# Attention with the scores made a second time, keys on the partitions, instead of transposing P

**Profile.** The page is one execution under the profiler, slowest core; times in us unless marked ns, Lnnn a source line. Parts: engine busy times, 40 slices in busy tenths (PEclk is TensorE's granted clock), DMA queues, the critical chain, the costliest instruction groups (busy, mean ns, idle before and its releaser), DMA issues.

```text
span 2810.0 us, 41969 instructions
## 1 busy us (share of the span) xinstructions
PE 2772.4 (99%) x14906; PEld 2206.4 (79%) x14906; DVE 1625.6 (58%) x2489; ACT 1371.0 (49%) x2594; POOL 485.1 (17%) x602
## 2 busy tenths in 40 slices
PE   8999999999999999999999999999999999999998
PEld 6777777777776888888888888888877777777775
DVE  5866866866867443434343434344666666666666
ACT  5866866866867343534343443434333333333331
POOL 2111211211211030302021211212120220220200
PEclk9999999999999999999999999999999999999999
DMA  5333323323334310101010101031210010010001
GB/s 176 92 81 101 84 76 99 99 77 84 97 85 150 112 53 0 53 0 52 0 52 0 52 0 52 8 133 46 68 38 16 30 46 16 31 46 16 31 31 45
DMA packets 52350, 163.40 MB, mean 58 GB/s; under 512 B 8672, under 2 KB 8672, under 8 KB 42592
## 3 DMA queue, kind: packets, MB, share of 16 engines
q1 hardware_dynamic: 52192, 161.26, 18.7%
HBM read 85.73 MB, written 25.17 MB: 39 GB/s over the span
## 4 chain that ended last, share of the span: by engine, by line
PE 95%; ACT 2%; DVE 1%; issue 1%; DMA 0%; SPq 0%; ACTq 0%; DVEq 0%
PE bank L745 50%; PE bank L771 12%; PE bank L456 7%; PE bank L378 5%; PE bank L487 4%; PE bank L910 4%; PE bank L433 4%; PE bank L393 3%; PE bank L537 3%; ACT P L449 1%; PE bank L277 1%; PE bank L497 1%; PE bank L1232 1%; PE bank L227 0%; DMA bo<-outb 0%
## 5 line engine op out<-in xcount | busy, mean ns | idle before, releaser
L745 PE MATMUL bank<-h,up 128*128 128x512 f32 x6144 | 1431.4, 391 | 0.7 <-issue 0.7
L745 PEld LDWEIGHTS bank<-h,up 128*128 128x128 f32 x6144 | 1149.9, 188 | 241.0 <-issue 1.4
L449 ACT ACTIVATE P<-bank,negmax 128x512 f32<-128x512 f32 x512 | 352.7, 691 | 108.4 <-DVE negmax L438 102.4
L762 ACT ACTIVATE act<-bank 128x512 f32<-128x512 f32 x256 | 153.2, 598 | 491.0 <-PE bank L745 343.0
L438 DVE TENSOR_REDUCE negmax<-bank 128x1 f32<-128x512 f32 x512 | 341.1, 682 | 83.4 <-PE bank L433 83.4
L771 PE MATMUL bank<-hidden,dn 128*128 128x512 f32 x1536 | 367.6, 389 | 0.0
L801 DVE TENSOR_TENSOR prod<-bank,act 128x512 f32<-128x512 f32 x128 | 88.5, 692 | 472.2 <-PE bank L745 472.2
L771 PEld LDWEIGHTS bank<-hidden,dn 128*128 128x128 f32 x1536 | 288.3, 188 | 59.8
L456 PE MATMUL bank<-ident,P 128*128 128x128 f32 x2048 | 309.7, 274 | 10.8 <-ACT ss L316 5.7
L456 PEld LDWEIGHTS bank<-ident,P 128*128 128x128 f32 x2048 | 249.7, 141 | 80.9 <-issue 13.9
L975 ACT ACTIVATE act<-hid 128x512 f32<-128x512 f32 x128 | 81.0, 632 | 362.8 <-DVE hid L997 362.8
(11 more groups left out here) (116 smaller groups left out, 2718.4 us busy)
## 6 DMA issues: line engine op xcount, KB each, us to landing
QK<-stage SPq DMA_DIRECT2D x384, 128.0 KB, 2.4
xr<-x SPq DMA_DIRECT2D x24, 1024.0 KB, 4.8
xn<-x SPq DMA_DIRECT2D x23, 1024.0 KB, 4.9
x<-xr SPq DMA_DIRECT2D x16, 1024.0 KB, 3.9
rawB<-wB SPq DMA_DIRECT2D x16, 768.0 KB, 6.0
rawC<-wC SPq DMA_DIRECT2D x16, 512.0 KB, 3.6
out<-xr SPq DMA_DIRECT2D x7, 1024.0 KB, 3.9
rawD<-wD SPq DMA_DIRECT2D x8, 512.0 KB, 5.8
```

The source lines that it names most:

```text
L449: act_.activation(P[:, n % 4], bank[S_BANK[n % 3]][:, :], ACT.Exp, bias=negmax[:, n:n + 1], accum_out=sums[:, n // UN % 2, c:c + 1]).then_ ...
L745: mm = pe.matmul(bank[to][:, :], up[:, p, a, D * half + 128 * kt:D * half + 128 * kt + 128], h[:, par, c, kt], start=(k == 0), stop=(k == 11))
L762: act_.activation(act[:, p], bank[G_BANK][:, :], func).then_inc(s_act, 1)
```

**Old kernel.**

| | us |
|---|---|
| median of 3 runs (lowest, highest) | 2812.47 (2810.56, 2812.7) |
| the profiled execution, its time | 2811.8 |
| the profiled execution, its span | 2810.0 |
| attention stage, 0 to 934 us: PE busy | 910.04 |
| attention stage: DVE busy | 640.92 |
| attention stage: ACT busy | 654.52 |
| the period of one attention tile, 599.84 to 708.53 | 108.69 |
| in that period: PE, DVE, ACT busy | 107.74, 75.68, 78.30 |

**Computes.**

```python
def _attention(x, W_q, W_k, W_v, W_o):          # x: 8 x 512 x 512, float32
    scale = sqrt(N_HEADS / dm)
    q = split(x @ W_q.T); k = split(x @ W_k.T); v = split(x @ W_v.T)
    attn = softmax(scale * einsum('bnqd,bnkd->bnqk', q, k), axis=-1)
    o = einsum('bnqk,bnkd->bnqd', attn, v)
    return o.transpose(0, 2, 1, 3).reshape(b, l, dm) @ W_o.T

x = x + a_alpha * _attention(_ada_rmsnorm(x, t, gamma, beta), W_q, W_k, W_v, W_o)
x = x + f_alpha * _swiglu(_ada_rmsnorm(x, ...), ...)     # SwiGLU, 512 -> 2048 -> 512
# second layer: RMS norm, gated up projection, quantized down projection
```

**Patch.** P is no longer transposed. The scores of an "octet" (4 heads, 256 queries, 8 units; 8 octets a tile) are still made with queries on the partitions, two octets' slots ahead, but only the maximum is taken from them. The eight columns of negative maxima are transposed by TensorE into a row form, split in two parts by ScalarE and VectorE, and four small transfers put them as rows 96 and 97 of the stacked Q, against which K has rows of ones. A second matmul with K as the stationary operand then makes scores minus maximum with the keys on the partitions, ScalarE's exp writes `PT` directly (no row sums), and the sums over the keys are made by TensorE: ones (128x32) times each of the four key blocks, 16 more float32 matmuls an octet of the same shape as those of `values`. One group has its reciprocal taken over 128x512 values. The shifted scores read `QK` as long as an octet is worked on, so the stacking transfers of a group now wait for them. The transposes of P, their copies, `Rb`/`Rx` and the transposes of the sums are gone; scores have two banks instead of three; the next tile's norm is divided between GpSimd, ScalarE and VectorE; the loops over the tiles are unrolled on TensorE, SP and GpSimd.

In `scores`, `take_shared` picks one of two banks in turn and waits for the reader of the entry two before. `stack_job(k // 2)` is called at odd k, behind `rows_place` of octet k + 1.

```diff
+MODS_AT = ((1, 5), (2, 1), (3, 0), (3, 7))
+HI_AT = ((3, 3), (3, 4), (3, 5), (4, 0))
+LO_AT = ((3, 5), (3, 6), (4, 0), (4, 1))
+PROJECT = (2, 2, 2, 2, 2, 1, 0, 1, 2, 2, 2, 2, 2, 2, 0, 0)
+def score_of(k, r):
+    return (k + 1, 4 + r) if r < 4 else (k + 2, r - 4)
...
+        def scores(pe, b, n, j):
+            o = OCT * b + n
+            to = take_shared(pe, b, ("score", n, j))
+            i, u = place_of(o)
+            if o % 2 == 0 and j == 0:
+                pe.wait_ge(s_stk[i], STACK * (o // 4 + 1))
+            hh, qt = j // 2, j % 2
+            pe.matmul(to[:, :], QK[0:96, i, 0, hh, 256 * u + 128 * qt:256 * u + 128 * qt + 128],
+                      QK[0:96, i, 1, hh], start=True, stop=True).then_inc(s_S, 1)
+        def rows(pe, b, n):
+            pe.wait_ge(s_nm, 8 * o + 8)
+            pe.transpose(to[0:8, 0:128], negmax[:, c:c + 8], ident[:, :]).then_inc(s_mt, 1)
+        def rows_place(sp, b, n):
+            sp.wait_ge(s_ml, o + 1)
+            for a in range(2):
+                for qt in range(2):
+                    sp.dma_start(QK[96 + a:97 + a, i, 0, :, c:c + 128].bitcast(F),
+                                 mrow[4 * qt:4 * qt + 4, a].bitcast(F)).then_inc(s_mr, 16)
+        def shifted(pe, b, k, r):
+            if r == 0:
+                pe.wait_ge(s_mr, ROWS * (o + 1))
+            at_least(pe, s_exp, 8 * o + r - 1)
+            for t in range(2):
+                mm = pe.matmul(bank[E_BANK[r % 2]][:, 256 * t:256 * t + 256],
+                               QK[:, i, 1, hh, 256 * half + 128 * t:256 * half + 128 * t + 128],
+                               QK[:, i, 0, hh, 256 * u:256 * u + 256], start=True, stop=True)
+        def probs(act_, b, k, r):
+            act_.activation(PT[k % 2][:, 2 * half:2 * half + 2, hh],
+                            bank[E_BANK[r % 2]][:, :].rearrange("p (t q) -> p t q", t=2), ACT.Exp)
-        def transpose(pe, b, n):
-        def evacuate(eng, b, n):
-        def sums_to_features(pe, jobs, b, g):
-        def group_recip(dve, b, g):
-        def group_repeat(dve, b, g):
-        def group_rx(act_, jobs, b, g):
...
+        def key_sums(pe, b, k):
+            pe.wait_ge(s_exp, 8 * o + 8)
+            for kt in range(4):
+                for hh in range(4):
+                    mm = pe.matmul(bank[SUM_BANK][32 * hh:32 * hh + 32, 256 * (k % 2):256 * (k % 2) + 256],
+                                   ones[:, 0:DH], PT[k % 2][:, kt, hh], start=(kt == 0), stop=(kt == 3))
+            mm.then_inc(s_sum, 1)
+        def group_norm(dve, b, g):
+            dve.wait_ge(s_sum, OCT * b + 2 * g + 2)
+            dve.reciprocal(Of[:, :], bank[SUM_BANK][:, :]).then_inc(s_rec, 1)
+            dve.wait_ge(s_PV, OCT * b + 2 * g + 2)
+            dve.tensor_tensor(Of[:, :], bank[PV_BANK][:, :], Of[:, :], ALU.mult).then_inc(s_of, 1)
...
         def pe_A(pe, b, last):
...
+            for k in range(OCT):
+                for r in range(8):
+                    shifted(pe, b, k, r)
+                    n, j = score_of(k, r)
+                    scores(pe, b, n, j)
+                    if r == 6 and k > 0:
+                        key_sums(pe, b, k - 1)
+                        values(pe, b, k - 1)
+                    project_pair(pe, jobs, b, k // 2, sum(PROJECT[:i]), sum(PROJECT[:i + 1]))
+                    if r == 4 and (k + 1 < OCT or not last):
+                        rows(pe, b, k + 1)
...
         def dve_A(dve, b, last):
...
+                        neg_max(dve, b, n, j)
+                    if r == 4 and (k + 1 < OCT or not last):
+                        rows_lo(dve, b, k + 1)
+                    if k % 2 == 1 and (k < 4 or not last) and r in (1, 6):
+                        g, which = k // 2, r // 6
+                        stage_lo(dve, jobs, b, g, which, 2 * (GR * b + g + 2) + which + 1)
+                    if r == 5 and k in (3, 5, 7): group_lo(dve, b, (k - 3) // 2)
+                    if r == 7 and k in (2, 4, 6): group_norm(dve, b, (k - 2) // 2)
...
+            def stack_job(g):        
+                sp.wait_ge(s_pjf[i], before + 1)
+                sp.wait_ge(s_E, 8 * (OCT * b + 2 * g + 2))
+                stack(sp, g)
```

More of the change, by code:

```diff
@@ L26 @@
 UN = 16
[L27 to L35, removed]
+OCT = 2 * GR
+ROWS = 4 * 16
 EPS = 1e-6
@@ L49, with shared_order @@
 JOBS_TILE = (["Q0", "Q1", "Q2", "Q3", "V0", "V2", "O0", "O2"],
-             ["K0", "R0", "K1", "R1", "K2", "R2", "K3", "R3", "V1", "V3", "O1", "O3"])
+             ["K0", "K1", "K2", "K3", "V1", "V3", "O1", "O3"])
 JOBS_LAST = (["Q0", "Q1", "O0", "O2"],
-             ["K0", "R0", "K1", "R1", "R2", "R3", "O1", "O3"])
-VALUE_PARTS = ((0, 0), (0, 0), (0, 0), (0, 0), (0, 4), (0, 0), (0, 0), (0, 0))
-PROJECT = (2, 2, 2, 2, 0, 2, 2, 0)
+             ["K0", "K1", "O1", "O3"])
+MODS_AT = ((1, 5), (2, 1), (3, 0), (3, 7))
[4 more added lines that the diff above has]
+    return (k + 1, 4 + r) if r < 4 else (k + 2, r - 4)
+def shared_order(last):
+    order = [("norm_sum", 0, 0)]
+    for k in range(OCT):
+        for r in range(8):
+            order.append(("score",) + score_of(k, r))
+            if r == 4:
+                order.append(("row", k + 1, 0))
+            if r == 6 and k == 0:
+                order.append(("norm_rows", 0, 0))
+    return [e for e in order if e[1] < OCT or not last]
+SHARED = [shared_order(False), shared_order(True)]
 def at_least(eng, semaphore, value):
@@ L87, in build @@
         wsum = place("wsum", [128, B], F, SM + 2112)
[L88 to L90 removed]
+        negmax = place("negmax", [128, 8 * OCT], F, SM + 2176)
         amax = place("amax", [128, 2, KT], F, SM + 2624)
@@ L180, in build @@
         s_exp = sem("s_exp")
-        s_T = sem("s_T")
-        s_evA = sem("s_evA")
-        s_evV = sem("s_evV")
+        s_mt = sem("s_mt")
+        s_mh = sem("s_mh")
+        s_ml = sem("s_ml")
+        s_mr = sem("s_mr")
+        s_E = sem("s_E")
+        s_sum = sem("s_sum")
         s_PV = sem("s_PV")
@@ L253, in first_squares_even @@
         def first_squares_even(act_):
-            for kt, to in ((0, ss), (2, Rx)):
+            for kt, to in ((0, ss), (2, sq2)):
                 piece_loaded(act_, kt)
@@ L419, in stack @@
                                  ).then_inc(s_stk[g % 2], 16)
[L422 to L434, removed]
@@ L472, in values, with place_of @@
[L472 to L484, removed]
+        def place_of(k):
+            return k // 2 % 2, k % 2
@@ new lines, in shared_at, with shared_bank, take_shared @@
+        def shared_at(b, entry):
+            return SHARED[b == B - 1].index(entry)
+        def shared_bank(b, entry):
+            return bank[S_BANK[shared_at(b, entry) % 2]]
+        def take_shared(pe, b, entry):
+            i, tile = shared_at(b, entry) - 2, b
+            if i < 0:
+                tile, i = b - 1, i + len(SHARED[0])
+            kind, n, j = SHARED[tile == B - 1][i]
+            if kind == "score":
+                at_least(pe, s_nm, 8 * (OCT * tile + n) + j + 1)
+            elif kind == "row":
+                at_least(pe, s_ml, OCT * tile + n + 1)
+            elif kind == "norm_sum":
+                pe.wait_ge(s_rc, 4 * (tile + 1) + 1)
+            else:
+                pe.wait_ge(s_nr, tile + 2)
+            return shared_bank(b, entry)
@@ new lines, in scores, with neg_max @@
+        def scores(pe, b, n, j):
[7 more added lines that the diff above has]
+                      QK[0:96, i, 1, hh], start=True, stop=True).then_inc(s_S, 1)
+        def neg_max(dve, b, n, j):
+            o = OCT * b + n
+            dve.wait_ge(s_S, 8 * o + j + 1)
+            c = 8 * (o % OCT) + 4 * (j % 2) + j // 2
+            dve.reduce_max(negmax[:, c:c + 1], shared_bank(b, ("score", n, j))[:, :], AX.X,
+                           negate=True).then_inc(s_nm, 1)
@@ new lines, in shifted @@
+        def shifted(pe, b, k, r):
+            o, (i, u) = OCT * b + k, place_of(k)
+            if r == 0:
+                pe.wait_ge(s_mr, ROWS * (o + 1))
+            at_least(pe, s_exp, 8 * o + r - 1)
+            half, hh = r // 4, r % 4
+            for t in range(2):
+                mm = pe.matmul(bank[E_BANK[r % 2]][:, 256 * t:256 * t + 256],
+                               QK[:, i, 1, hh, 256 * half + 128 * t:256 * half + 128 * t + 128],
+                               QK[:, i, 0, hh, 256 * u:256 * u + 256],
+                               start=True, stop=True)
+            mm.then_inc(s_E, 1)
@@ new lines, in probs, with values @@
+        def probs(act_, b, k, r):
+            o = OCT * b + k
+            act_.wait_ge(s_E, 8 * o + r + 1)
+            if r == 0:
+                at_least(act_, s_PV, o - 1)
+                at_least(act_, s_sum, o - 1)
+            half, hh = r // 4, r % 4
+            act_.activation(PT[k % 2][:, 2 * half:2 * half + 2, hh],
+                            bank[E_BANK[r % 2]][:, :].rearrange("p (t q) -> p t q", t=2), ACT.Exp).then_inc(s_exp, 1)
+        def values(pe, b, k):
+            o, g = OCT * b + k, k // 2
```

(242 more changed lines are left out.)

145 lines of the change are left out of this document (44 added, 101 removed).

**After the run.** The kernel now needs 12.2% more time.

| | before | changed |
|---|---|---|
| median of 4 runs, us (lowest to highest) | 2812.43 (2810.56 to 2812.7) | 3154.66 (3151.4 to 3156.12) |
| ratio, 95% interval | | 1.1217 [1.1197, 1.1236] |
| profiled span, us | 2810.0 | 3149.6 |
| one attention tile, us (mean of 4 before, of 3 after) | 109.0 | 150.3 |
| of that, PE busy and PE idle, us | 108.0, 1.0 | 122.3, 28.0 |

What follows compares the result with a forecast made beforehand. TensorE was taken to bound the attention stage: 107.5 + 13 + 13 + 5 = 138.5 us a tile, 30 more than now; eight times that, less about 13, is +225 us. Forecast 3035 us, 8 times in 10 between 2930 and 3110.

Steps and rivals of the forecast that it cites:

- the two waits: Attention tile, TensorE: new waits for the reciprocal and for the stack of Q and K, 13 us a tile each.
- TensorE's own work, at full clock: Attention tile: transposes out, second scores, key sums and row transposes in, +3 us; with small waits gone, 107.5 us.
- small waits of before: Attention tile, TensorE: some 4 us of small waits were to fall away with the change.
- waits for the stack: First scores of the group after next: 12 transfers fill 8.3 us, needed after 4.2; 4.4 us, three times a tile, 13 us.
- waits for a maximum behind the reciprocal, and of the output projection for the last group: VectorE's order: about 4 us stall in three groups, 1.5 us in the last; 13 us a tile.
- wait for the four transfers of the rows of maxima: Octet 0 of a tile waits 2 us for its rows.
- slots shorter than a maximum: Attention tile: slots with no projection, shorter than the 0.68 us of a maximum, cost 3 us.
- the sum of the waits: Attention tile: 13 us reciprocal, 13 us stack and 5 us smaller waits added to TensorE's work, 31 us a tile.
- Outside the tiles: First and last tile: about 13 us taken off eight tiles' cost for stacks and waits they lack.
- The reciprocal: VectorE, between two maxima: some 7 ns a column makes 128x512 last about 4 us, an estimate.
- The key sums: TensorE: they repeat the shape of `values`, 1.86 us an octet, 14.9 us a tile.
- The way to the other side: Whole kernel: reciprocal at a copy's rate, stack hidden, only TensorE's sum counts, 2800 us; faster was given 0.05.

**Why the prediction was right in its direction and too low.**

The main cause: in each attention tile TensorE now waits six times, three times 5.4 us for the stacked Q and K and three times 3.1 us for a maximum that stands behind the reciprocal over 128x512 in VectorE's order, and it runs its next matmuls at half clock. The kernel went from 2812.43 to 3154.66 us. With one of the 12 stacking transfers kept and a copy in place of the reciprocal, so that both waits go, it took 2880.4 us, and 274 of the 342 us were gone. Forecast were 3035 us (2930 to 3110); the direction and the two waits were right, the size was not. A tile grew from 109.0 to 150.3 us; its parts:

| | forecast, us a tile | measured |
|---|---|---|
| TensorE's own work, at full clock | 107.5 (about 4 us of small waits of before falling away) | 111.6 (both waits removed) |
| waits for the stack | 13 | 16.3 |
| waits for a maximum behind the reciprocal, and of the output projection for the last group | 13 | 9.3 + 0.8 |
| wait for the four transfers of the rows of maxima (2); slots shorter than a maximum (3) | 5 | 1.5; none seen |
| the half clock behind the waits | not in the sum | 10.7 |
| tile | 138.5 | 150.3 (the rows add to it within rounding) |

- **The step that failed** is the sum of the waits, taken as if a wait cost only itself: what was 31 us a tile in the forecast came to 28 us of waits and 10.7 us of half clock. The forecast has no term for the clock: in the kernel before it was 1.00 throughout a tile, and nothing was put down for what waits would do to it. PE busy was 122.3 us a tile with the waits and 111.6 without them, for the same matmuls: 10.7 us, some 86 us in eight tiles, of the 120 us that the forecast fell short. The mean granted clock over whole tiles was 0.89 with both waits and 1.00 without them. With the waits for the stack removed alone it was 0.94, and 122.3 - 117.0 = 5.3 us of this went; with the reciprocal's alone 0.91, and 122.3 - 119.7 = 2.6; the last 2.8 go only when both are gone.
- **Outside the tiles** the forecast took 13 us off, for the stacks and waits that the first and the last tile lack. Measured were 9 us more: SwiGLU starts 339.6 us later, and eight times 41.3 are 330.4. That is 22 us of the 120. The first tile took 156.7 us, 6.4 more than the mean of the next three, and the first two stacks are waited for as well. The other parts of a tile miss by amounts that nearly cancel.
- **TensorE's work**: the reckoning that the transposes going out and the second scores and key sums coming in leave about 3 us more held (111.6 against 108.0, 3.6 more). That 4 us of small waits would fall away did not hold: before, TensorE was idle for 1.0 us a tile, so the 4 us had no place to come from, as its busy time of 107.74 in 108.69 us had said.
- **The stack**: its 12 transfers were forecast to fill 8.3 us, read from the bytes per slice, with 4.2 us of other work of TensorE beside them. The forecast wait of 4.4 us is not their difference, 4.1. It takes 9.7 us from the last shifted scores to the first use; the 4.2 us were right (9.7 - 5.4 = 4.3), so the wait is 5.4 us.
- **The reciprocal**: about 4 us forecast from 7 ns a column, which itself gives 3.6 us for 512; 3.35 us measured. Its wait was 3.1 us, not 4, and the 0.8 us wait for the last group was forecast as 1.5. The Trainium skill, in "VectorE: DVE Perf Modes", section "First, the fixed hardware budget", has reciprocal as an iterative divide with a repeat count of 8. What the traces show beside it: a copy of the same 512 columns in its place took 0.68 us, the reciprocal about five times that.
- **The key sums** (ones times the exponentials on TensorE): forecast 14.9 us a tile. With three of four key blocks left out, and both waits removed, a tile was 10.2 us shorter; at that price all four cost 13.6 us (an estimate). They are a real cost: that kernel took 2799.85 us, 0.4% less than the one before. But they are the smaller part: the two waits with their clock cost 35.9 us.
- **The way to the other side**, 2800 us if only TensorE's work counted, was worked out with the small waits that were not there. With both waits removed the kernel is still 2.5% slower than before: 5.4 us a tile is 43 of those 68 us, and the rest lies outside the eight equal tiles; the scores' two waits for the first two stacks, 11.9 us together, are part of it.

The sums over one key block with both waits in place have no time: 95 us less was expected, but 1536 values of `Of`, which takes the reciprocals of these partial sums, were not finite, and the kernel gave no result. That the key sums cost the same there is argued only; 16.8 us busy a tile there against 15.5 without the waits fits the half clock that catches some of them.

**What to carry to other kernels.**

Where an engine is at 99%, replacing its work by other work of the same length gains nothing, and a new wait comes on top; look at how many slots ahead each operand is asked for, and compare that with the time from its last reader to its landing. Count a wait of TensorE of some microseconds as more than itself: here six waits a tile, 25.6 us together, cost 10.7 us more in matmuls at half clock, 1.8 us each. A slow instruction on an engine that is half idle still stops the one that is full, if it stands in order ahead of something that frees a bank; here two score banks covered 2.3 us of the 5.4 us that passed between two scores (3.35 us of reciprocal, a product and a maximum), and TensorE waited for the other 3.1.

**What the runs showed of the hardware that was not expected.**

The issue of a transfer took about as long for 2 KB as for 128 KB. In the chain of waits of the changed kernel (start us, us, what) a stacking transfer of 128 KB (L432) holds SP for 0.60 to 0.65 us before the next one starts, and a transfer of the rows, 2 KB (L507), for nearly as long:

```profile
675.03 0.57 SPq L507
...
721.99 0.65 SPq L432
...
729.15 2.33 DMA QK<-stage
```

The eleven ahead of the last took 7.16 us. It does not follow that fewer, larger transfers would be quicker: while the stack went on, from 690 to 697.6 us, the DMA engines were busy for 0.85 of the time at 194 GB/s, and at that rate the stack's 1.57 MB take 8.1 us whoever issues them. Issue and bytes run at nearly the same pace here, and no run tells which of them sets it.

A wait of the same length did not always cost the clock. In the kernel with the stack's waits removed, three successive waits of 3.1 us for a maximum, each with a row of a stretch in or around the wait and one of the 4 us behind it (PEclk, the granted clock, is the column after the busy times):

```profile
core 0: us, PE busy (x) PEld busy (x) DVE busy (x) ACT busy (x) POOL busy (x), PEclk, DMA share, GB/s
226.00:229.00 3.00, 0.62 (x4) 0.37 (x2) 2.90 (x3) 1.53 (x4) 0.00 (x0) 1.00 0.00 0
229.70:233.70 4.00, 3.99 (x19) 3.18 (x20) 3.56 (x7) 2.57 (x7) 0.00 (x0) 1.00 0.00 0
250.00:254.00 4.00, 1.53 (x9) 1.15 (x7) 3.90 (x3) 1.87 (x4) 0.00 (x0) 1.00 0.00 0
254.00:258.00 4.00, 3.37 (x12) 2.85 (x13) 3.06 (x5) 1.49 (x3) 0.00 (x0) 0.69 0.00 0
278.00:281.00 3.00, 0.26 (x1) 0.26 (x2) 2.90 (x4) 0.94 (x2) 0.67 (x1) 0.74 0.00 0
281.00:285.00 4.00, 4.00 (x12) 3.32 (x13) 2.19 (x5) 1.04 (x2) 0.00 (x0) 0.50 0.00 0
```

After the first the clock stayed at 1.00, after the second it read 0.69, and after the third 0.50 for the whole 4 us. In the changed kernel, which has both waits, the 4.1 us behind a 5.4 us wait for the stack read 0.50. With both waits removed, the longest wait in four tiles is 1.5 us, and it read 1.00 over all four.
